# Layer 2 of a four-layer network: expert routing by masks and products, and the next expert's rows turned between the up and the down products

## The chip, the cores and the metric

The kernel runs on one core of a Trainium2 chip. The metric is the time of one execution on the device, in microseconds (us), as the median of several runs. Five engines work side by side, each on its own list of instructions: TensorE (PE in the trace; PEld is its loading of the stationary operand), VectorE (DVE), ScalarE (ACT), GpSimd (POOL) and SyncE (SP). They wait for each other through semaphores. Transfers (DMAs) are issued by SyncE, ScalarE or GpSimd and carried out by 16 DMA engines.

## The reference

Four layers in turn, each `x = x + ffn(cond(x))` over 4096 tokens (8 sequences of 512) of 256 values. In layer 2, which the change touches, the recurrent part gives rows h after a layer norm, and the feed-forward part is a mixture of 7 experts (E = 7) with room for 732 rows each (CAP = 1.25 x 4096 x 2 / 7, rounded up), beside an expert that all tokens share:

```
logits = h @ Wr
top_vals, top_idx = jax.lax.top_k(logits, TOP_K)            # TOP_K = 2
gates = jax.nn.softmax(top_vals, axis=-1)
idx = top_idx.T.reshape(-1)                                 # all first choices, then all second ones
onehot = jax.nn.one_hot(idx, E_ROUTED, dtype=jnp.int32)
pos = jnp.sum(jnp.cumsum(onehot, axis=0) * onehot, axis=-1) - 1
keep = pos < CAPACITY
xe = jnp.zeros((E_ROUTED, CAPACITY, D), h.dtype).at[idx, pos_c].set(h[tok], mode='drop')
ye = jnp.einsum('ecf,efd->ecd', jax.nn.silu(xe @ W1) * (xe @ W3), W2)
out_slots = ye[idx, pos_c] * (gat * keep)[:, None]          # gathered back, two per token, added
```

The place of a token in its expert is thus a running count: over the first choices of all tokens in the order sequence by sequence, then over the second choices.

## The kernel before

The program runs stage by stage (`run_stage`): a recurrent scan and a feed-forward part for each of four layers. Tokens lie in the order t * 8 + b, in 32 tiles (NT) of 128 partitions; 8 groups (GROUPS) have 4 tiles each. `layer2_scan` leaves the normed rows in SBUF as `h_rows` (hN) and the router's scores as `scores`, and adds the shared expert. `l2_ffn` (L1649) is the function that changes. It has three blocks, and all engines meet between two blocks.

**Routing block (L1673 to L1824).** GpSimd fills a tile `zeros` of 122 partitions (RP) and 256 columns (L1709). SyncE writes it with one transfer of 122 x 42 runs of 1 KB over the whole of `expert_in` (L1703) in memory, and waits for it (L1705). VectorE finds the two best experts of each token (L1757, L1760), and makes 0/1 `masks`, 128 x 512 (L1766). For the count it needs the tokens in sequence along one partition: a loop over the 8 groups has TensorE turn the masks (L1735) and VectorE copy them into `one_T`, 8 partitions, in order of sequence and time (L1779). One scan of 8192 elements counts (L1784). A second loop copies the counts back (L1789), has TensorE turn them (L1742), and picks the count of the token's own expert (L1793, L1798). Then come `goes` (L1808), the row of expert_in for each choice, or one out of bounds where the expert is full, and `comes` (L1810) and `gate` (L1811) for the way back. GpSimd waits for the zeroing, and for each group for VectorE's copies of indices and rows (`fill`, L1814 and L1817), and then scatters: 64 indirect transfers (L1721), each of 128 rows of 1 KB, two per tile.

**Expert block (L1827 to L1939).** A loop over 7 experts, its tiles single. SyncE issues for the first expert rows (L1852, 122 partitions x 6 x 1 KB), W1, W3 (L1854, L1855) and W2 (L1858), 1 MB each. For each further expert rows, W1 and W3 follow once the up products of the present one are done, W2 once its down products are. TensorE, per expert: turns the rows, 12 transposes (L1877), with VectorE copying them to `rowsT` (L1929, 4 copies; the second half of the transposes waits for the copies of the first); the up products in 16 steps of 8 records, 366 columns each (L1890); the down products, 48 matmuls of 256 columns, 96 records (L1900). ScalarE takes the sigmoid (L1912), VectorE makes `silu` (L1935) and `hid` (L1938); ScalarE copies `y` (L1917) and issues its transfer to `expert_out` (L1919).

The order on TensorE comes from the code alone:

```
with pe.Fori(0, E) as e:
    pe.wait_ge(s_rows, e * 16 + 16)
    ... 12 transposes ...
    pe.wait_ge(s_w13, e * 32 + 32)
    ... up products ...
    pe.wait_ge(s_w2, e * 16 + 16)
    pe.wait_ge(hid_ready, e * UP + UP)
    ... down products ...
```

**Combine block (L1942 on).** Gathers two rows per token from expert_out and adds them with their gates; unchanged.

Of the kernel before, what the change touches and what calls it, by code (L numbers as in the profile page):

```python
# [14 lines left out]
P = 128  # L15
# [1633 lines left out]
def l2_ffn(nc, sem, xT, ident, hN, scores, out, a):  # L1649
# [14 lines left out]
    with ExitStack() as ctx:  # L1664
# [4 lines left out]
        goes, comes = sb("goes", [P, NT, 2], U32), sb("comes", [P, NT, 2], U32)  # L1669

        with ExitStack() as inner:
# [3 lines left out]
            def ps(n, s):  # L1676
                return inner.enter_context(nc.psum_tensor(f"l2r_ps_{n}", s, F32))

            iota_e, first = sb("iota_e", [P, E8]), sb("first", [P, E8])
            top, idx, idx_f = sb("top", [P, NT, 8]), sb("idx", [P, NT, 8], U32), sb("idx_f", [P, NT, 2])  # L1680
            masks = sb("masks", [P, NT, 2, E8])
            d1, e1, s1 = sb("d1", [P, NT]), sb("e1", [P, NT]), sb("s1", [P, NT])
            one_T = sb("one_T", [E8, 2, B, T])
            count = sb("count", [E8, 2, B, T])
            count_s = sb("count_s", [E8, 2, GROUP])
            pos, base, keep, tmp = (sb(n, [P, NT, 2]) for n in ("pos", "base", "keep", "tmp"))
            prod = sb("prod", [P, TILES, 2, E8])
            goes_s = sb("goes_s", [P, 2, 2 * TILES], U32)
            send = sb("send", [P, 2, TILES, D])
            zeros = sb("zeros", [RP, D])  # L1690
            r_ps, o_ps = ps("r", [P, GROUP]), [ps(f"o{j}", [E8, GROUP]) for j in range(2)]
            names = ("consts", "zeroed", "zero_ready", "exp_in", "expd", "dve_c", "dve_d", "masked", "one_pre",
                     "one_ready", "counted", "cnt_staged", "cnt_pre", "cnt_used", "placed", "passed")
            (consts, zeroed, zero_ready, exp_in, expd, dve_c, dve_d, masked, one_pre, one_ready, counted, cnt_staged,
             cnt_pre, cnt_used, placed, passed) = (sem(f"l2r_{n}") for n in names)

            send_ready, sent = ([sem(f"l2r_{n}{p}") for p in range(2)] for n in ("send_ready", "sent"))
            block = inner.enter_context(nc.Block())

            @block.sync  # L1700
            def _(sp):
                sp.wait_ge(zero_ready, 1)
                sp.dma_start(xe.rearrange("(j p) d -> p j d", p=RP),  # L1703
                             zeros[:].unsqueeze(1).broadcast_to([RP, E * RT, D])).then_inc(zeroed, 16)
                sp.wait_ge(zeroed, 16)  # L1705

            @block.gpsimd
            def _(pool):
                nc.gpsimd.memset(zeros[:], 0.0).then_inc(zero_ready, 1)  # L1709
                nc.gpsimd.iota(iota_e[:], pattern=[[1, E8]], base=0, channel_multiplier=0,  # L1710
                               allow_small_or_imprecise_dtypes=True).then_inc(consts, 1)
                nc.gpsimd.iota(first[:], pattern=[[CAP, E8]], base=0, channel_multiplier=0,
                               allow_small_or_imprecise_dtypes=True).then_inc(consts, 1)
                pool.wait_ge(zeroed, 16)
                with pool.Fori(0, GROUPS // 2) as i:
                    for p in range(2):
                        pool.wait_ge(send_ready[p], i + 1)
                        carry(pool, passed)
                        for t in range(TILES):
                            for j in range(2):  # L1720
                                nc.gpsimd.indirect_dma_start(  # L1721
                                    out=xe, out_offset=bass.IndirectOffsetOnAxis(
                                        ap=goes_s[:, p, 2 * t + j:2 * t + j + 1], axis=0),
                                    in_=send[:, p, t, :], in_offset=None, bounds_check=ROWS - 1,
                                    oob_is_err=False).then_inc(sent[p], 16)
                for p in range(2):
                    pool.wait_ge(sent[p], GROUPS // 2 * (2 * TILES * 16))
# [26 lines left out]
            def _(dve):  # L1754
                ch = Chain(dve, dve_c)
                for t in range(NT):
                    last = nc.vector.max(top[:, t, :], scores[:, t, :])  # L1757
# [61 lines left out]
                for p in range(2):  # L1819
                    fill(p, p)  # L1820
# [640 lines left out]
```

## Time and profile before

| | us |
|---|---|
| median of 3 runs | 5717.36 |
| lowest, highest | 5716.53, 5729.44 |
| profiled execution, its own time | 5721.61 |
| its span in the trace | 5719.9 |
| routing block up to the first scatter | 3117.5 to 3228.8 of the span |
| scatters, to the start of the expert block | to 3317.8 |
| experts' products | 3344.4 to 3814.4 |
| mean granted TensorE clock over the span | 0.742 of 2.4 GHz |

All places in the trace are us from the start of the span. The 1.7 us between the span and the time lie around the program and stay as they are. The page gives TensorE 4727.6 us busy, 83% of the span, VectorE 2503.7, ScalarE 1576.7 and GpSimd 609.6. These are means over stages with different limits, so the parts below are read by stretch. A matmul of this kernel in float32 stands in the trace as two records. "Idle before" names the time an engine waited and who ended it; "issue" there means that the profile shows nobody who did.

### The profile page before, as it was taken

To read this page: it belongs to the slowest core of one execution; us is meant where nothing else is said; L and a number is where in the kernel's file an instruction comes from. 1 tells how busy PE (TensorE), PEld (TensorE's weight loads), DVE (VectorE), ACT (ScalarE), POOL (GpSimd) and SP (SyncE) were. 2 spreads that over 40 slices of the span, in tenths; PEclk is the share of its full clock that TensorE was granted. 3 is DMA by queue.
4 is the path that set the end of the run, shared out by engine and by line. 5 is a ranking of instruction groups with operands and counts; after the bars stand their busy time and mean duration, and the time that the engine had idled before them with its cause. 6 is when DMAs were issued, how large, how long until landed. Compare 5 with 4: busy or idle time off the path is not lost. (4 is left out here: it accounts for less than half of the span.)

```text
span 5719.9 us, 207392 instructions
## 1 busy us (share of the span) xinstructions
PE 4727.6 (83%) x84926; PEld 3971.0 (69%) x84934; DVE 2503.7 (44%) x13908; ACT 1576.7 (28%) x9151; POOL 609.6 (11%) x593
## 2 busy tenths in 40 slices
PE   6775568999999998699998269965999999998566
PEld 5774147888888887588886246644888888887233
DVE  1114854455555553244444222225555555555211
ACT  2221222333333332122221011101444444443111
POOL 0000000111111112100010310013000000000144
PEclk6555665899999999699999579985555555555788
DMA  0000010344334445300000122222000000000243
GB/s 35 3 2 17 0 47 3 119 139 137 126 132 147 138 139 180 128 2 2 2 2 10 52 69 65 65 59 86 4 4 4 4 4 4 4 4 4 72 88 75
DMA packets 140979, 311.43 MB, mean 54 GB/s; under 512 B 17508, under 2 KB 109956, under 8 KB 124506
## 3 DMA queue, kind: packets, MB, share of 16 engines
q0 software_dynamic: 41856, 188.63, 10.6%
q1 hardware_dynamic: 93128, 104.96, 5.9%
q8 instruction: 681, 11.16, 0.8%
q10 hardware_dynamic: 5138, 5.25, 0.3%
q14 instruction: 176, 1.44, 0.1%
HBM read 238.61 MB, written 63.71 MB: 53 GB/s over the span
## 5 line engine op out<-in xcount | busy, mean ns | idle before, releaser
L319 PE MATMUL l_ifg<-l_hi,l_wp 128*128 128x8 f16 x12288 | 559.5, 169 | 38.8 <-issue 32.5
L319 PE MATMUL l_ifg<-l_lo,l_wp 128*128 128x8 f16 x12288 | 566.8, 169 | 3.3 <-DVE l_lo L413 3.3
L319 PEld LDWEIGHTS l_ifg<-l_hi,l_wp 128*128 128x128 f16 x12288 | 450.8, 105 | 142.2 <-DVE l_hi L408 104.0
L319 PEld LDWEIGHTS l_ifg<-l_lo,l_wp 128*128 128x128 f16 x12288 | 460.7, 105 | 4.7 <-DVE l_lo L413 4.7
L362 ACT ACTIVATE l_s_if<-l_ifg 128x16 f32<-128x16 f32 x1024 | 189.4, 185 | 698.2 <-PE l_ifg L319 636.1
L1017 PE MATMUL l_ps_h<-l_rowsT,l_wbuf 128*128 128x128 f32 x1920 | 343.3, 298 | 23.3 <-issue 15.6
L397 DVE TENSOR_TENSOR l_fc<-l_s_if,l_cell 128x8 f32<-128x8 f32 x1024 | 172.0, 168 | 395.7 <-ACT l_s_if L362 395.7
L298 PE MATMUL l_ifg<-x_T,l_wx 128*128 (+1 forms) x792 | 302.2, 487 | 21.9 <-DVE l_wx L382 21.9
L1027 PE MATMUL l_ps_y<-l_wbuf,l_hid 128*128 128x256 f32 x960 | 299.4, 408 | 8.0 <-DVE l_y L1233 8.0
L1017 PEld LDWEIGHTS l_ps_h<-l_rowsT,l_wbuf 128*128 128x128 f32 x1920 | 271.3, 196 | 34.4 <-issue 19.7
L118 PE MATMUL l_pre<-l_hi,l_wp 128*128 128x8 f16 x4096 | 196.2, 171 | 105.8 <-ACT l_hi L211 105.8
L1611 DVE TENSOR_TENSOR l_lo<-l_ring,l_hi 128x16 f16<-128x16 f32 x512 | 111.8, 218 | 378.8 <-ACT l_ring L1555 373.6
L118 PEld LDWEIGHTS l_pre<-l_hi,l_wp 128*128 128x128 f16 x4096 | 165.0, 107 | 144.9 <-ACT l_hi L211 138.3
L234 DVE TENSOR_TENSOR l_lo<-l_ring,l_hi 128x16 f16<-128x16 f32 x512 | 89.8, 175 | 397.8 <-ACT l_ring L212 397.8
L319 PE MATMUL l_o<-l_hi,l_wp 128*128 128x8 f16 x4096 | 263.3, 168 | 0.0
L319 PE MATMUL l_o<-l_lo,l_wp 128*128 128x8 f16 x4096 | 263.3, 168 | 0.0
L1315 DVE TENSOR_TENSOR l_rh_hi<-l_r,l_ring 128x16 f16<-128x16 f32 x512 | 90.0, 176 | 370.0 <-ACT l_r L1133 365.5
L1554 ACT ACTIVATE l_hi<-l_ps_pre 128x16 f16<-128x16 f32 x512 | 94.3, 184 | 535.3 <-PE l_ps_pre L118 535.3
L1101 ACT ACTIVATE l_hid<-l_ps_h,l_wbuf 128x128 f32<-128x128 f32 x480 | 176.5, 368 | 205.9 <-PE l_ps_h L1017 181.4
L371 ACT ACTIVATE l_tc<-l_cell 128x8 f32<-128x8 f32 x1024 | 214.3, 209 | 62.0 <-DVE l_cell L402 12.7
L319 PEld LDWEIGHTS l_o<-l_hi,l_wp 128*128 128x128 f16 x4096 | 230.7, 104 | 0.0
L319 PEld LDWEIGHTS l_o<-l_lo,l_wp 128*128 128x128 f16 x4096 | 230.7, 104 | 0.0
(400 smaller groups left out, 11203.2 us busy)
## 6 DMA issues: line engine op xcount, KB each, us to landing
l2e_w<-in_L_ffn_W_dram SPq DMA_DIRECT2D x21, 1024.0 KB, 13.5
l_rows<-l_expert_in SPq DMA_DIRECT2D x120, 128.0 KB
l_expert_out<-l_y SPq DMA_DIRECT2D x120, 128.0 KB
l3e_w<-in_L_ffn_w_dram SPq DMA_DIRECT2D x48, 256.0 KB, 3.5
expert_in<-l2r_zeros SPq DMA_DIRECT2D x1, 5124.0 KB
l2e_rows<-expert_in SPq DMA_DIRECT2D x7, 732.0 KB
expert_out<-l2e_y ACTq DMA_DIRECT2D x7, 732.0 KB
x_T<-in_xT_dram SPq DMA_DIRECT2D x1, 4096.0 KB, 13.4
```

The costliest lines, as they stand in the source:

```text
L118: last = nc.tensor.matmul(out, w[:, part, k, cols], state[:, k], start=False, stop=True, skip_group_check=True)
L298: nc.tensor.matmul(out, wx[:, k, cols(g, m)], xT[:, k, bass.ds(base, COLS)], start=first, stop=False, skip_group_check=True)
L319: last = nc.tensor.matmul(sums(p, g, m)[:, at:at + B], wp[:, part, k, cols(g, m)], state[j][:, k], start=False, stop=True, skip_group_chec ...
L362: nc.scalar.activation(s_if[m][:], pre_ifg[p][m][:, I_:F_ + 1, at:at + B], ACT.Sigmoid, scale=back).then_inc(if_done[m], 1)
L371: nc.scalar.activation(tc[m][:], cell[m][:], ACT.Tanh).then_inc(tc_done[m], 1)
L397: nc.vector.tensor_tensor(fc[m][:], s_if[m][:, F_], cell[m][:], ALU.mult)
L1017: last = nc.tensor.matmul(h_ps[c % 2][:, 0:P], wbuf[m % 3][:, k * H + c * P:k * H + (c + 1) * P], rowsT[:, m % 2, k, :], start=(k == 0), s ...
L1027: last = nc.tensor.matmul(y_ps[:], hid[:, m % 2, c, :], wbuf[m % 3][:, AT_W2 + c * D:AT_W2 + (c + 1) * D], start=(c == 0), stop=(c == HC - 1))
L1101: nc.scalar.activation(hid[:, m % 2, c, :], h_ps[c % 2][:, 0:P], ACT.Relu, bias=wbuf[m % 3][:, AT_B1 + c:AT_B1 + c + 1]).then_inc(hid_read ...
L1315: nc.vector.tensor_tensor(rh_hi, r[:], prev, ALU.mult).then_inc(rh_hi_ready, 1)
L1554: nc.scalar.activation(hi[:], src, ACT.Tanh, scale=back).then_inc(hi_ready, 1)
L1611: nc.vector.tensor_tensor(lo[:], ring[:, p, :, at:at + B], hi[:], ALU.subtract).then_inc(lo_ready, 1)
```

## The change

In `l2_ffn` alone:

- The count is made another way. The masks, 128 x 512, stay as they are. Two products with constant 0/1 matrices give, for each tile, the number of tokens of the same sequence in the tile (`same`, into t_ps) and that of those before it (`lower`, into r_ps). VectorE adds up over the tiles with one scan of 512 elements per partition, and two small products (`earlier`, `every`, 16 columns) add what the sequences before and the first choices hold. Both loops over groups, `one_T` and `count` are gone.
- The zeroing has the same bytes and the same 122 partitions, but each partition writes, for each of 7 experts, one run of 6 KB (`zeros` is now 122 x 1536).
- GpSimd scatters without a loop, straight from `h_rows` and `goes`, after one wait for `goes`.
- The weight tiles are double, stand outside the blocks, and the weights of experts 0 and 1 are issued in the routing block behind the zeroing.
- `rows` and `rowsT` are double. The loop over experts is written out. Rows of expert e + 1 are turned (TensorE and VectorE) after the up products of expert e and ahead of its down products.

```
+        w1, w3, w2 = sb("w1", [P, 2, KC, F]), sb("w3", [P, 2, KC, F]), sb("w2", [P, 2, FC, D])
...
-            zeros = sb("zeros", [RP, D])
+            zeros = sb("zeros", [RP, RT * D])
...
                 sp.wait_ge(zero_ready, 1)
-                sp.dma_start(xe.rearrange("(j p) d -> p j d", p=RP),
-                             zeros[:].unsqueeze(1).broadcast_to([RP, E * RT, D])).then_inc(zeroed, 16)
+                sp.dma_start(xe.rearrange("(e p t) d -> p e (t d)", p=RP, t=RT),
+                             zeros[:].unsqueeze(1).broadcast_to([RP, E, RT * D])).then_inc(zeroed, 16)
+                for e in range(2):
+                    load_w13(sp, e)
+                    load_w2(sp, e)
                 sp.wait_ge(zeroed, 16)
...
                 pool.wait_ge(zeroed, 16)
-                with pool.Fori(0, GROUPS // 2) as i:
-                    for p in range(2):
-                        pool.wait_ge(send_ready[p], i + 1)
...
+                pool.wait_ge(placed, 1)
+                carry(pool, passed)
+                for t in range(NT):
+                    for j in range(2):
+                        nc.gpsimd.indirect_dma_start(
+                            out=xe, out_offset=bass.IndirectOffsetOnAxis(ap=goes[:, t, j:j + 1], axis=0),
+                            in_=hN[:, t, :], in_offset=None, bounds_check=ROWS - 1,
+                            oob_is_err=False).then_inc(sent, 16)
...
+                pe.wait_ge(masked, 1)
+                nc.tensor.matmul(t_ps[:], same.rearrange("p t b -> p (t b)"), m, start=True, stop=True)
+                nc.tensor.matmul(r_ps[:], lower.rearrange("p t b -> p (t b)"), m, start=True,
+                                 stop=True).then_inc(ranked, 1)
+                pe.wait_ge(of_b_ready, 1)
+                nc.tensor.matmul(b_ps[:, 0, :], earlier[:], of_b[:], start=True, stop=True)
+                nc.tensor.matmul(b_ps[:, 1, :], every[:], of_b[:], start=True, stop=True).then_inc(b_pre, 1)
...
+                ch.link(nc.vector.tensor_tensor_scan(run.rearrange("p r t -> p (r t)"), flat, flat, 0.0,
+                                                     ALU.add, ALU.max))
...
+                for e in range(E):
+                    if e >= 2:
+                        sp.wait_ge(ab_pre, (e - 1) * UP)
+                    sp.dma_start(rows[:, e % 2], xe[e * CAP:(e + 1) * CAP, :].rearrange("(t p) d -> p t d", p=RP)
+                                 ).then_inc(s_rows[e % 2], 16)
+                    if e >= 2:
+                        load_w13(sp, e)
+                        sp.wait_ge(y_pre, (e - 1) * RT)
+                        load_w2(sp, e)
...
+                turn(0)
+                for e in range(E):
                     pe.wait_ge(rowsT_ready, e * 4 + 4)
...
                             last.then_inc(ab_pre, 1)
-                    pe.wait_ge(s_w2, e * 16 + 16)
+                    if e + 1 < E:
+                        turn(e + 1)
+                    pe.wait_ge(s_w2[e % 2], e // 2 * 16 + 16)
...
@block.vector, at the end of each expert's products
+                    if e + 1 < E:
+                        turn(e + 1)
```

The two places at which instructions move, as the program lists them. First SyncE's list in layer 2, from the zeroing on, before:

```order
L1703 DMA expert_in<-l2r_zeros 122x42x256
...
L1852 DMA l2e_rows<-expert_in 122x6x256
L1854 DMA l2e_w<-in_L_ffn_W_dram 128x2x1024
L1855 DMA l2e_w<-in_L_ffn_W_dram 128x2x1024
L1858 DMA l2e_w<-in_L_ffn_W_dram 128x8x256
```

and now:

```order
L1711 DMA expert_in<-l2r_zeros 122x7x1536
L1674 DMA l2f_w<-in_L_ffn_W_dram 128x2x1024
L1675 DMA l2f_w<-in_L_ffn_W_dram 128x2x1024
L1678 DMA l2f_w<-in_L_ffn_W_dram 128x8x256
...
L1844 DMA l2e_rows<-expert_in 122x6x256 x3
```

The weights of two experts (the second set reads the same and is left out) now stand behind the zeroing and ahead of the rows.

Second, TensorE's list at the border between two experts. Before, the loop's last instructions and, after the branch, its first:

```order
L1890 MATMUL l2e_ps_a<-l2e_rowsT,l2e_w 128x366 x2
L1890 MATMUL l2e_ps_b<-l2e_rowsT,l2e_w 128x366 x2
L1900 MATMUL l2e_ps_y<-l2e_w,l2e_hid 122x256 x16
...
L1870 COMPARE_AND_BRANCH
```

and now, with the first instructions of the next expert behind:

```order
L1876 MATMUL l2e_ps_a<-l2e_rowsT,l2f_w 128x366 x2
L1876 MATMUL l2e_ps_b<-l2e_rowsT,l2f_w 128x366 x2
L1860 MATMUL l2e_ps_t<-ident,l2e_rows 128x122 x12
L1888 MATMUL l2e_ps_y<-l2f_w,l2e_hid 122x256 x48
L1876 MATMUL l2e_ps_a<-l2e_rowsT,l2f_w 128x366 x2
L1876 MATMUL l2e_ps_b<-l2e_rowsT,l2f_w 128x366 x2
```

The twelve transposes have moved from behind the down products to ahead of them. VectorE's four copies to rowsT (L1917 now) stand behind the last `hid` of the expert.

## Rows read from the trace of the kernel before

**Rows 1.** Busy time by stretch: length, PE, PEld, DVE, ACT, POOL, clock, DMA share, GB/s

```profile
3117.50:3221.80 104.30, 43.56 (x192) 34.81 (x192) 52.95 (x173) 1.51 (x2) 0.51 (x3) 0.51 0.13 48
...
3228.80:3317.80 89.00, 0.00 (x0) 0.00 (x0) 5.27 (x12) 0.01 (x1) 62.76 (x64) 0.50 0.16 55
...
3344.40:3814.40 470.00, 443.65 (x1640) 305.93 (x1640) 132.71 (x248) 69.12 (x153) 0.00 (x0) 0.98 0.20 60
```

**Rows 2.** Waits, routing block: engine, line waited for, total us, times, longest

```profile
POOL expert_in L1721 <- issue: 130.0, 64, 110.8
...
SPq L1672 <- DMA expert_in<-l2r_zeros: 109.5, 1, 109.5
```

**Rows 3.** DMA queues from 3119 to 3219 us: packets, MB, share of 16 engines

```profile
DMA packets 4720, 4.84 MB, mean 48 GB/s; under 512 B 0, under 2 KB 4719, under 8 KB 4719
...
q1 hardware_dynamic: 4719, 4.83, 13.6%
```

**Rows 4.** DMA queues from 3 to 12 us (load of x_T, 128 partitions)

```profile
DMA packets 232, 3.80 MB, mean 422 GB/s; under 512 B 0, under 2 KB 0, under 8 KB 0
```

**Rows 5.** Groups of instructions on DVE, routing block: busy us, mean ns, idle before

```profile
L1784 DVE TENSOR_TENSOR_SCAN l2r_count<-l2r_one_T 8x8192 f32<-8x8192 f32 x1 | 17.2, 17211 | 0.0
...
L1760 DVE FIND_INDEX8 l2r_idx<-l2r_top,scores 128x8 uint32<-128x8 f32 x32 | 4.4, 161 | 0.0
...
L1766 DVE TENSOR_TENSOR l2r_masks<-l2r_iota_e,l2r_idx_f 128x512 f32<-128x512 f32 x1 | 0.7, 693 | 0.0
```

**Rows 6.** Timeline from `goes` to the first up product: start us, us, engine

```profile
3219.86 0.22 DVE L1808 TENSOR_TENSOR l2f_goes<-l2r_tmp,l2r_base 128x64 uint32<-128x64 f32 x1
...
3228.87 1.20 POOL L1721 DMA_INDIRECT expert_in<-l2r_send,l2r_goes_s  x1 [110.81 <-issue]
...
3309.87 0.97 POOL L1721 DMA_INDIRECT expert_in<-l2r_send,l2r_goes_s  x1 [0.30 <-issue]
3317.78 0.26 SPq L1852 DMA_DIRECT2D l2e_rows<-expert_in  x1
...
3339.56 2.99 PE L1877 MATMUL l2e_ps_t<-ident,l2e_rows 122*128 122x122 f32 x12 [122.88 <-DMA l2e_rows<-expert_in]
...
3344.42 2.81 PE L1890 MATMUL l2e_ps_a<-l2e_rowsT,l2e_w 128*128 128x366 f32 x4 [1.87 <-DMA l2e_w<-in_L_ffn_W_dram]
```

**Rows 7.** Timeline of PE at the first border, and at the fourth

```profile
3387.49 20.95 PE L1900 MATMUL l2e_ps_y<-l2e_w,l2e_hid 128*122 128x256 f32 x96 [1.80 <-DVE l2e_hid L1938]
3408.28 0.79 PE L1877 MATMUL l2e_ps_t<-ident,l2e_rows 122*128 122x122 f32 x6
...
3412.47 2.70 PE L1890 MATMUL l2e_ps_a<-l2e_rowsT,l2e_w 128*128 128x366 f32 x4 [2.10 <-DMA l2e_w<-in_L_ffn_W_dram]
...
3416.72 1.39 PE L1890 MATMUL l2e_ps_a<-l2e_rowsT,l2e_w 128*128 128x366 f32 x4
...
3616.21 1.50 PE L1890 MATMUL l2e_ps_a<-l2e_rowsT,l2e_w 128*128 128x366 f32 x4 [1.79 <-DMA l2e_w<-in_L_ffn_W_dram]
...
3618.77 1.39 PE L1890 MATMUL l2e_ps_a<-l2e_rowsT,l2e_w 128*128 128x366 f32 x4
```

**Rows 8.** DVE: the last hid of expert 0, and the copies to rowsT

```profile
3386.80 0.54 DVE L1938 TENSOR_TENSOR l2e_hid<-l2e_ps_b,l2e_silu 128x366 f32<-128x366 f32 x1
...
L1929 DVE COPY l2e_rowsT<-l2e_ps_t 128x366 f32<-128x366 f32 x28 | 14.0, 535 | 177.9 <-PE l2e_ps_t L1877 177.8
```

**Rows 9.** Busy time by stretch while the first expert's weights are loaded

```profile
3333.00:3338.00 5.00, 0.00 (x0) 0.00 (x0) 0.00 (x0) 0.00 (x0) 0.00 (x0) 0.50 1.06 246
3338.00:3343.00 5.00, 2.96 (x12) 2.09 (x12) 2.03 (x4) 0.00 (x0) 0.00 (x0) 0.50 1.00 333
```

**Rows 10.** A memset on POOL in the last layer: busy us, mean ns

```profile
L2108 POOL MEMSET l3r_wg_pad<- 128x2048 f32 x1 | 1.8, 1794 | 0.0
```

**Rows 11.** Timeline: the last expert's output is issued, the next block begins

```profile
3815.02 0.24 ACTq L1919 DMA_DIRECT2D expert_out<-l2e_y  x1
3832.79 0.17 DVE L2009 COPY l2c_comes_s<-l2f_comes 128x8 uint32<-128x8 uint32 x1 [39.46 <-PEq L1827]
```

More of the change, by code:

```diff
@@ L1677, in ps @@
                 return inner.enter_context(nc.psum_tensor(f"l2r_ps_{n}", s, F32))
+            JE = 2 * E8
             iota_e, first = sb("iota_e", [P, E8]), sb("first", [P, E8])
+            ones, later, row_b = sb("ones", [P, P]), sb("later", [P, P]), sb("row_b", [P, B])
+            same, lower, b_lower, b_first = (sb(n, s) for n, s in (("same", [P, P // B, B]), ("lower", [P, P // B, B]),
+                                                                   ("b_lower", [P, B]), ("b_first", [P, 1])))
+            every, earlier = sb("every", [P, P]), sb("earlier", [P, P])
             top, idx, idx_f = sb("top", [P, NT, 8]), sb("idx", [P, NT, 8], U32), sb("idx_f", [P, NT, 2])
@@ L1729, in _ @@
+                pool.wait_ge(sent, NT * 2 * 16)
             @block.tensor
             def _(pe):
[L1731 to L1737 removed]
@@ L1738, in _ @@
-                with pe.Fori(0, GROUPS) as g:
-                    pe.wait_ge(cnt_staged, g + 1)
-                    for t in range(TILES):
-                        for j in range(2):
-                            last = nc.tensor.matmul(r_ps[:, (2 * t + j) * E8:(2 * t + j + 1) * E8],
-                                                    count_s[:, j, t * P:(t + 1) * P], ident[0:E8, 0:E8],
-                                                    start=True, stop=True)
-                    last.then_inc(cnt_pre, 1)
+                m = masks.rearrange("p t j e -> p (t j e)")
@@ new lines, in _ @@
+                ch.link(nc.vector.tensor_tensor(base_in, m, spread(first[:], 2 * NT), ALU.mult))
+                ch.link(nc.vector.tensor_reduce(base.rearrange("p t j -> p (t j)"), base_in, AX_X, ALU.add))
+                dve.wait_ge(b_pre, 1)
+                ch.link(nc.vector.tensor_tensor(base_b[:], b_ps[:, 0, :], before[:, :, 0], ALU.subtract))
+                ch.link(nc.vector.tensor_tensor(base_b[:, E8:], b_ps[:, 1, 0:E8], base_b[:, E8:], ALU.add))
+                ch.link(nc.vector.tensor_tensor(off[:], before[:], along(base_b[:], NT), ALU.add))
@@ L1907, in _ @@
                 act.nop().then_inc(y_out, 16)
-                with act.Fori(0, E) as e:
+                for e in range(E):
                     for f in range(FC):
@@ L1924, in _, with turn @@
             def _(dve):
-                with dve.Fori(0, E) as e:
+                def turn(e):
                     for k in range(KC):
```

165 lines of the change are left out of this document (61 added, 104 removed).

## The prediction

> **What bounds the kernel now.** I first looked at which part of the run the change touches, with the busy time by stretch [rows 1]. The routing of layer 2 runs from 3117.5 us, its scatter from 3228.8 us, and the seven experts' products from 3344.4 to 3814.4 us. In the routing stretch no engine is the limit: VectorE is busy 53.0 of 104.3 us, TensorE 43.6. What does not stop is the DMA, at 48 GB/s. In the experts' stretch TensorE is busy 443.7 of 470.0 us, so 26 us can be had there without making it faster.
>
> Next, the waits [rows 2]. GpSimd, which issues the scatters, sat idle 110.8 us before the first, and SyncE waited 109.5 us for one transfer, the zeroing of expert_in. That wait starts at 3118.2 us and so ends at 3227.7 us. VectorE wrote the first destinations, `goes`, at 3219.9 us [rows 6]. So two chains end close together, and the zeroing ends last, by some 6 us after VectorE's copies. **A shorter counting chain alone is worth nothing here**: what counts is when the zeroing ends.
>
> The zeroing moves 5124 KB (5.247 MB) in runs of 1 KB. A stretch of 100 us holds 4.84 MB of it at 13.6% of 16 engines [rows 3]: it keeps 2.2 DMA engines busy, 24.2 GB/s on each of two. Other transfers with 128 partitions reach 422 GB/s [rows 4] and 333 GB/s [rows 9] with all 16. The zeroing and the load of an expert's rows have 122 partitions.
>
> Last, the timeline of TensorE at an expert's border [rows 7] and VectorE beside it [rows 8].
>
> **The change part by part, in us against the profiled 5721.6.**
>
> *The counting.* Both loops over groups go, with 16 + 16 copies of 8 partitions, and the scan of 8192 elements (17.2 us [rows 5]) becomes one of 512 (17.2 x 512/8192 = 1.1). Added are three waits on TensorE for four products, some eleven operations of 512 elements at 0.69 us [rows 5] (7.6 us) and a dozen small ones. Kept are the top-2 search (FIND_INDEX8 4.4 us [rows 5] and its MAX8) and the gates. I estimate the new chain at 27 us, so `goes` is ready near 3145 us. Even at three times that it ends before the zeroing. Cover: the zeroing. Without it this part would be worth about 80 us, which is a rival below. Term: 0.
>
> *The zeroing.* It is now 122 x 7 runs of 6 KB. Outermost are still 122 partitions on both sides, so I keep two engines. Per run: 1 KB at 24.2 GB/s is 42.3 ns [rows 3]; 16 KB (232 runs make 3.80 MB) at 422/16 = 26.4 GB/s is 621 ns [rows 4]. A straight line through both gives 235 ns for 6 KB, and 427 runs on each engine take 100.3 us instead of 108.4: -8. The memset ahead of it grows from 256 to 1536 columns; 2048 columns cost 1.79 us [rows 10], so 1536 cost about 1.3: +1. Term: **-7**. Bounds: -9 (26.4 GB/s) and +1 (24.2 GB/s). The Trainium skill, "DMA: Bandwidth & Descriptors", section on why a DMA increments its semaphore by 16, says that a transfer uses the largest number of engines up to 16 that divides the slowest dimension of both sides; for 122 that is 2. The trace agrees: 2.2 engines busy. By this rule the routing's 80 us stay hidden. The same page's specifications give about 27 GiB/s per engine; by that figure the zeroing would take an estimated 90.5 us and the sum would be 10 us lower.
>
> *Weights of experts 0 and 1 behind the zeroing*, six transfers of 1 MB (6.29 MB) on SyncE's queue. Nobody waits for SyncE there until the scatters end. They share DMA engines with the scatters, whose pitch is 1.278 us for 64 of them (3228.87 to 3309.87 [rows 6]). At 333 GB/s [rows 9] they need 19 us, and the scatters have 80. Bounds: 0 and +19 (all of it in front of GpSimd). I take **+1.5**, near 0, since the pitch is GpSimd's own time with DMA mostly idle. The scatters' source is now h_rows itself, which removes VectorE's staging copies; GpSimd never waited for them after the first.
>
> *The first expert.* From the issue of its rows (3317.78) to the first turn was 21.8 us, to the first up product 26.6 [rows 6]. The last expert's output, the same 732 KB over 122 partitions but alone in the queues, takes 17.8 us to the next stage's first operation [rows 11]; so without the weights behind it the rows should be ready 4 us sooner. The wait for weights after the turn goes, about 1.9 of the 4.9 us between turn and product, less the last copy. Term: **-5.5**; bounds -7.5 and -1.5.
>
> *The borders.* Now rows of e+1 are turned between up and down of e. At each of six borders the stretch from the end of down to the start of up goes: 3408.28 to 3412.47 = 4.2 us [rows 7]; the six last 3.9 to 4.2, together -24.2. Put in: TensorE can turn the first half at once, but its copies to rowsT stand on VectorE behind the last hid product (3386.80 + 0.54 = 3387.34 [rows 8]). Two copies at 0.54 us [rows 8] and the hops between the engines, then the last three transposes, 0.13 each (0.79 for six [rows 7]): down starts near 3389.0 instead of 3387.49, +1.5 each, +9. What is late next: nothing, rows e+1 were issued 60 us before and weights one expert before.
>
> *The clock at the borders.* After the old gap TensorE's granted clock fell to 1.2 GHz at five of six borders: the first eight matmul records of the up products took 3416.72 - 3412.47 = 4.25 us against 3618.77 - 3616.21 = 2.56 us where it did not [rows 7], 1.7 each. Those go: -8.5. The new border has 3.3 us with only the twelve transposes (1.6 us) between dense products, the old 4.2 us with the same; so some may fall again. Bounds: 0 and six (10.2). The old idle of 1.8 us ahead of down never made it fall, so I take half: +5.1. Term of both paragraphs: **-18.6**.
>
> Sum: -7 + 1.5 - 5.5 - 18.6 = **-29.6**, so 5721.6 - 29.6 = 5692.0. The profiled execution lies 4.2 us above the median of the three runs, 5717.36, and inside their spread of 12.9; I take off half: **5690**.
>
> **The rivals.**
>
> *A. The zeroing ends early.* If the larger runs spread over all engines (422 GB/s [rows 4]: 12 us) the counting chain decides, scatters start near 3146 instead of 3229, and 83 us go in place of the 7: 5690 - 76 = **5614**. Against it: every transfer with 122 partitions in the trace runs at 46 to 48 GB/s. Chance 0.06.
>
> *B. What is gained is given back to the queues.* The weights pass in front of the scatters (+17.5 beyond my term) or the clock falls at all six borders (+5): 5690 + 17.5 + 5 = **5712**, no measurable change. For it: the weights start just as the scatters do. Against: the stretch of the scatters had 16% of the DMA engines busy [rows 1]. Chance 0.11.
>
> *C. Slower: larger runs move slower on an engine.* Loads with runs of 4 KB moved 333 GB/s at a share of 1.00, 20.8 GB/s per engine, and 246 at 1.06 in the stretch before [rows 9], 15.4. At 15.4 the zeroing takes 170 us and all engines wait: 62 us more than now, so 5690 + 7 + 62 = **5759**. It turns the sum positive by over 0.3% from about 160 us (16.4 GB/s). Against: rows 4 have still larger runs at 26.4. Chance 0.05.
>
> **How the numbers follow.** A measurement of this kernel tells a change from none at about 0.3%, 17 us. The forecast has 0.78, A 0.06, B 0.11, C 0.05. Faster: forecast and A, 0.84; same: B, 0.11; slower: C, 0.05. Range: below, the zeroing's -9, no clock falls (-5), the first expert's -7.5 and a low median: 5674. Above, it reaches into B: 5710. What is left out is A, C and a part of B.
>
> **What would show it.** The zeroing still near 50 GB/s and 99 to 108 us long; GpSimd's first scatter near 3222; `goes` near 3145; first up product about 20 to 22 us after the rows' issue instead of 26.6; up follows down without a gap; down 3.3 us after up; six borders 63.5 to 65.5 us apart (before 66 to 68). I am wrong if the first scatter comes before 3215 or after 3235, if the scatters' pitch leaves 1.28 us, or if down starts more than 4 us after up.

## The result, and the profile after

The changed kernel takes **5647.83 us** (median of 4 runs, 5642.31 to 5649.72); the kernel before, beside it on the same chip, 5716.94 us. The ratio is **0.9874, 95% interval 0.9857 to 0.9891**: 69 us less. Predicted were 5690, in a range from 5674 to 5710. The direction was right and the time was not: it lies 26 us below the range. The profiled execution took 5646.69 us, its span is 5644.8; the profiled execution before had a span of 5719.9, so 75.1 us are to be found.

I laid the two traces side by side at five marks.

| stretch | before | after | difference |
|---|---|---|---|
| start to the memset of `zeros` | 3117.55 | 3117.72 | +0.2 |
| to the memset of layer 3's `l_cell` | 813.9 | 773.0 | -40.9 |
| to the first `l_fc` of the LSTM scan | 24.2 | 23.2 | -1.0 |
| to its last `l_fc` | 1313.2 | 1284.5 | **-28.7** |
| to the end (last layer) | 451.1 | 446.3 | -4.8 |

The marks are points at which every kernel here does the same thing; `l_fc` is a product that VectorE forms at each step of layer 3's scan. Layer 2, which is all that the change touches, gave 41 of the 75 us (29.6 were predicted). The rest lies in unchanged code.

First layer 2, in the order of the prediction. The two lines of GpSimd that answer to [rows 2] and [rows 6], timeline of the kernel after:

```profile
3117.72 1.38 POOL L1720 MEMSET l2r_zeros<- 122x1536 f32 x1 [34.18 <-POOLq L2375]
...
3220.27 1.20 POOL L1738 DMA_INDIRECT expert_in<-h_rows,l2f_goes  x1 [100.30 <-DMA expert_in<-l2r_zeros]
```

The zeroing still decides when the scatters start: GpSimd waits 100.3 us for it. From the zeroing's issue (3117.89 before, 3119.13 after) to the first scatter it was 111.0 us and is 101.1. VectorE writes `goes` at 3141.64 us, 78.6 us ahead of the first scatter. The new counting, groups of instructions on VectorE (busy us, mean ns, idle before), beside [rows 5]:

```profile
L1777 DVE FIND_INDEX8 l2r_idx<-l2r_top,scores 128x8 uint32<-128x8 f32 x32 | 4.4, 156 | 0.0
...
L1791 DVE TENSOR_TENSOR_SCAN l2r_run<-l2r_tot 128x512 f32<-128x512 f32 x1 | 1.2, 1224 | 0.0
```

The scan is down from 17.2 to 1.2 us. Busy time by stretch, counting, scatters and experts, with the columns of [rows 1]:

```profile
3117.70:3141.60 23.90, 4.64 (x8) 2.03 (x8) 17.71 (x123) 1.51 (x2) 2.25 (x7) 0.60 0.12 48
3220.20:3308.80 88.60, 0.00 (x0) 0.00 (x0) 0.00 (x0) 0.00 (x0) 62.47 (x64) 0.50 0.27 94
3331.00:3774.00 443.00, 432.02 (x1640) 302.85 (x1640) 132.07 (x248) 68.98 (x153) 0.00 (x0) 1.00 0.19 56
```

The second line shows the early weights: 94 GB/s beside the scatters, before 55. But not all of them are there. SyncE took 81.5 us over the issue of the first weight transfer (from 3119.50), and from 3201 us on the weights ran beside the end of the zeroing, 191 GB/s between 3200 and 3220 us; about 2.8 of their 6.3 MB had landed when the scatters began (an estimate: 3.77 MB moved from 3200 to 3219 us, less the zeroing's 50 GB/s). The prediction had them start with the scatters. The scatters' pitch stayed at 1.28 to 1.29 us. The third line holds the same 1640 matmul records as the third of [rows 1] in 443 us instead of 470, at a granted clock of 1.00 instead of 0.98. The first expert and its border on TensorE, timeline, beside [rows 6, 7]:

```profile
3327.38 2.99 PE L1860 MATMUL l2e_ps_t<-ident,l2e_rows 122*128 122x122 f32 x12 [190.42 <-DMA l2e_rows<-expert_in]
...
3331.00 2.81 PE L1876 MATMUL l2e_ps_a<-l2e_rowsT,l2f_w 128*128 128x366 f32 x4 [0.63 <-DVE l2e_rowsT L1917]
...
3371.97 0.79 PE L1860 MATMUL l2e_ps_t<-ident,l2e_rows 122*128 122x122 f32 x6
3374.29 0.98 PE L1860 MATMUL l2e_ps_t<-ident,l2e_rows 122*128 122x122 f32 x6 [1.53 <-DVE l2e_rowsT L1917]
3375.11 20.89 PE L1888 MATMUL l2e_ps_y<-l2f_w,l2e_hid 128*122 128x256 f32 x96
...
3395.83 0.47 PE L1876 MATMUL l2e_ps_a<-l2e_rowsT,l2f_w 128*128 128x366 f32 x1
```

The rows were issued at 3308.84, so the first turn comes 18.5 us and the first up product 22.2 us behind it (before 21.8 and 26.6). At the border the first six transposes run at once, TensorE waits 1.53 us for VectorE's copies, down starts 3.1 us after the turn began, and up follows down without a pause. ("Up" and "down" are the up and the down products, the "turn" the twelve transposes.) The border's turns lie 63.22 us apart, each of them; before they lay 66.1 to 68.1 apart. The first up products run at full clock behind all six borders.

Now the unchanged code. In the LSTM scan of layer 3, TensorE runs a loop of 16 turns. Its waits in the kernel before (view of waits: total us, times, longest):

```profile
PE l_ifg L319 <- issue: 32.5, 15, 2.6
```

In the kernel after, this row doesn't exist. "Issue" is time in which TensorE waited for nothing that the profile shows. One of the 15, timeline of the kernel before, is the jump from the end of the loop to its start:

```profile
4115.95 0.77 PE L298 MATMUL l_o<-x_T,l_wx 128*128 x2
4116.52 0.31 PE L301 MATMUL l_o<-l_ones,l_b 96*128 96x128 bf16 x1
4118.80 0.48 PE L319 MATMUL l_ifg<-l_hi,l_wp 128*128 128x8 f16 x12 [1.97 <-issue]
```

It recurs each 82.3 us. What the instruction queue q8 brought in the scan, before (3960 to 5260 us) and after (3920 to 5190 us): packets, MB, share of 16 engines:

```profile
q8 instruction: 284, 4.65, 1.4%
```

```profile
q8 instruction: 268, 4.39, 1.4%
```

That is one packet of 16 KB fewer in each turn. The experiments had to settle whether these 29 us belong to the change.

### The profile page after: what moved, and what is told of

Same layout as the page of the kernel before. It is cut to its first block and busy times, and to the rows that moved or that the text cites. A ratio compares the mean times of both kernels' runs of the same rounds, so it can differ in the third digit from the quotient of the medians.

```text
span 5644.8 us, 206200 instructions
## 1 busy us (share of the span) xinstructions
PE 4681.8 (83%) x84750; PEld 3937.8 (70%) x84750; DVE 2460.2 (44%) x13849; ACT 1573.0 (28%) x9151; POOL 610.8 (11%) x597
## 3 DMA queue, kind: packets, MB, share of 16 engines
q10 hardware_dynamic: 5138, 5.25, 0.3%
```

## The experiments

**Theory.** The scan's stall is one of instruction fetch at the loop's jump back, and hangs on where TensorE's loop lies in its program. By a count in the compiled programs 2,779 instructions more stand ahead of that loop after the change, since it writes seven experts out in place of loops. The loop itself has 4,294 instructions and draws 17 packets of 16 KB a turn where it doesn't stall, some 253 instructions a packet; I took a block of 256, and 2,779 is 10 x 256 + 219. **Rival** (rival 2 in the expectations): something that layer 2's new code leaves behind. To shift the loop I put 8 to 236 drains ahead of the wait in which TensorE stands idle 21.9 us before the scan:

```diff
+            for _ in range(219):
+                pe.drain()
             pe.wait_ge(scaled, 1)
```

**b_pad8.** 

> The kernel before, with 8 drains more in TensorE's program ahead of layer 3's LSTM scan, put before a wait in which TensorE stands idle for 21.9 us, so that they cost nothing by themselves. Layer 2 is untouched. Theory (code placement): the scan's 15 back edges cost 2 us each in the kernel before and nothing in the changed kernel because TensorE's code ahead of the loop got longer; in the compiled program the loop's first instruction is TensorE's no. 66,814 (labels not counted), 2 ahead of a multiple of 256, and the stall is that of a loop whose first instructions are the last of a 16 KB block. With 8 more the loop begins 6 instructions behind that multiple: the stalls go, time 5717 - 29 = 5688 us. Rival 1 (another origin of the blocks): the place within the block is not known from the count alone, and 8 instructions shift nothing that matters: 5717 us, 15 stalls of 2 us. Rival 2 (not code placement at all, but something that layer 2's new code leaves behind, such as the clock or the memory layout): 5717 us here and with every other padding.

Measured: 0.9992 (0.9982 to 1.0001), the scan 1311.1 us, stalls and 284 packets as before. So the loop's start is not 2 instructions ahead of a block's end, as the bare count had it. This run leaves both rivals standing.

**b_pad219.** 

> The kernel before, with 219 drains more in TensorE's program at the same idle place ahead of the LSTM scan. The changed kernel has 2,779 TensorE instructions more ahead of that loop, which is 10 x 256 + 219: so here the loop stands at the same place within a 256-instruction block as in the changed kernel. Theory (code placement): no stall at the 15 back edges, the scan takes 1287 us instead of 1316, and the last layer behind it 442.5 instead of 447.2 us if that is placement too: 5717 - 29 = 5688 us, or 5683 with the last layer. Rival 2 (not code placement): 5717 us, stalls of 2 us at the 15 back edges. A cost of the drains themselves would show between the layer's start and its first product.

Measured: 5688.78 us, **0.9934 (0.9918 to 0.9951)**. The stalls are gone, 268 packets. The scan's first `l_fc` and last, from the view of tile `l_cell` (min, median, max ns, first and last start), before and here:

```profile
L397 DVE TENSOR_TENSOR l_fc<-l_s_if,l_cell x1024: 160/168/169, 3955.6 to 5268.8; 128x8 f32<-128x8 f32 x171
```

```profile
L399 DVE TENSOR_TENSOR l_fc<-l_s_if,l_cell x1024: 160/167/169, 3957.0 to 5236.3; 128x8 f32<-128x8 f32 x171
```

The scan takes 1279.3 us instead of 1313.2, with instructions that do nothing. That is 5 us less than in the changed kernel (1284.5), whose other engines' programs have shifted too: the second instruction queue brings 95 packets there and 80 here. Whether those are the 5 us was not tried. The last layer took 451.3 us as before, so the 4.8 us there are not due to the place of TensorE's code.

**a_pad37.** 

> The changed kernel, with 37 drains more in TensorE's program at the idle place ahead of the LSTM scan. 219 + 37 = 256, so the loop stands again at the place within a block that it has in the kernel before. Theory (code placement): the 15 stalls of 2 us come back and the time is 5648 + 29 = 5677 us, which is then what the change itself is worth (5717 - 5677 = 40 us); with the last layer's 4.7 us, 5682. Rival 2: 5648 us, no stalls.

Measured: 5688.09 us, **0.9938 (0.9921 to 0.9955)** of the kernel before. The stalls and the 284 packets are back. The scan's `l_fc` in the changed kernel and here, and the wait here:

```profile
L397 DVE TENSOR_TENSOR l_fc<-l_s_if,l_cell x1024: 159/167/170, 3914.0 to 5198.5; 128x8 f32<-128x8 f32 x171
```

```profile
L399 DVE TENSOR_TENSOR l_fc<-l_s_if,l_cell x1024: 161/167/169, 3919.6 to 5232.7; 128x8 f32<-128x8 f32 x171
PE l_ifg L321 <- issue: 34.1, 18, 2.6
```

The scan takes 1313.1 us instead of 1284.5. What the change is worth with the loop where it was: 5725.6 - 5688.1 = 37.5 us, by the interval 26 to 45. Rival 2 is out: layer 2's new code is all there, and the stalls with it.

What about the place decides was still open. **b_pad128.** 

> The kernel before, with 128 drains more at the idle place ahead of the LSTM scan. So far the stall is there with 0 and 8 more (and in the changed kernel with 37 more), not there with 219 more; where it is, the instruction queue q8 brings 284 packets of 16 KB in the scan (18 for each of 16 turns), where it isn't, 268 (17 a turn). The loop's body is 4,294 instructions, 16.8 packets of 256: it lies over 17 or over 18 of them, by where it begins. Theory (count of blocks): at 128 more it must still lie over 18 (only 57 of the 256 places give 17, and 219 more is one of them), so 284 packets and a stall of 2 us at each of 15 back edges. Rival (only places near the end of a block stall): no stalls, 1280 us for the scan.

Measured, one run: 284 packets, scan 1307.8 us, waits of 2.0 us each.

```profile
PE l_ifg L321 <- issue: 30.0, 15, 2.4
```

So the stall is not confined to places near the end of a block.

**b_pad192.** 

> The same with 192 drains more, 27 fewer than where the stall was gone. Theory (count of blocks): packets and stalls go together, 284 with stalls of 2 us or 268 without; which of the two the known places do not tell. Against the theory would speak 284 packets without stalls, or 268 with them.

Measured, one run: 5691.74 us, no stalls, 268 packets, scan 1278.8 us. Packets and stalls went together, as the count of blocks has it. They would also if the hint were simply in time over some range of places, which is the second reading from here on.

```diff
-            with hinted_loop(nc, pe, PAIRS) as i:
+            with pe.Fori(0, PAIRS) as i:
```

> The changed kernel, with the LSTM scan's loop on TensorE without its hint on the back edge (the loop is otherwise the same and begins at the same place, over 17 blocks of instructions). 
Measured, one run: scan 1317.0 us (1284.5 with the hint), so 2.2 us more for each of 15 jumps; the view of waits has 2.7 us at each:

```profile
PE l_ifg L319 <- issue: 40.3, 15, 3.0
```

The queue brought 18 packets a turn here too, at the very place that needed 17 with the hint. So an 18th packet need not mean that the loop lies over 18 blocks. Three more paddings and the hint's counterpart in the kernel before told the two readings apart.

**b_pad154.** 

> The kernel before, with 154 drains more at the idle place ahead of the LSTM scan. Free of the stall so far: 192 and 219. Theory (body over 17 or 18 blocks): at most 57 neighbouring places are free, 219 - 154 = 65 is wider, so here each of the 15 back edges stalls for 2 us, with 284 packets: 5718 us. Rival (the hint is in time at a wider range of places): no stall, 268 packets, 5688 us.

Measured, one run: 5724.62 us, stalls, scan 1313.9 us.

**b_pad173.** 

> The same with 173 drains more. By itself either theory allows both; together with 236 more it tells them apart: 236 - 173 = 63 is wider than 57, so by the theory of 17 or 18 blocks not both can be free of the stall. By the rival both may be.

Measured, one run: 5692.25 us, no stalls, scan 1277.3 us.

**b_pad236.** 

> The same with 236 drains more, 20 short of a whole block, which would be the kernel before again. Theory (17 or 18 blocks): stalls here, or at 173 more, or at both. Rival: free here and at 173 more.

Measured, one run: 5695.75 us, no stalls, scan 1280.0 us. Paddings of 173 and of 236 are both free of the stall, and are 63 apart, where by the theory of 17 or 18 blocks no free places could lie over 57 apart: that theory has fallen.

**b_nohint.** 

> The kernel before, with no hint on the back edge of TensorE's LSTM loop. In the changed kernel the same edit made 15 stalls of 2.7 us where there were none. If the hint does nothing at a place that stalls, the scan stays at 1314 us with stalls of 2.2 us. If it does something there too (it shortens the fetch, but not enough), the stalls grow to 2.7 us, and the scan to 1321 us.

Measured, one run: 5746.51 us, scan 1338.9 us, waits of up to 4.0 us. The expected 1321 was too low, but the sign is that of the second reading: by the scan's length the hint saves 1.7 us a jump even where 2.3 remain.

The scan by the place of its loop (first to last `l_fc`, the kernel before unless named):

| drains added | 0 | 8 | 128 | 154 | 173 | 192 | 219 | 236 | none, no hint |
|---|---|---|---|---|---|---|---|---|---|
| scan, us | 1313.2 | 1311.1 | 1307.8 | 1313.9 | 1277.3 | 1278.8 | 1279.3 | 1280.0 | 1338.9 |

The queue brought 268 or 269 packets at the four free places, 283 or 284 at the four others, and 299 in b_nohint. So a hinted jump back costs this loop either about 2 us or nothing, by its place. That the cost is an instruction fetch is what the place, the packets and the hint point to together. Why the range 173 to 236 is the good one was not found, nor whether the place counts modulo 256 in general: two pairs fit that, 0 and a_pad37 (11 x 256 further on), and 219 and the changed kernel (10 x 256). The Trainium skill, "Runtime: NRT & Kernel Launch", section on instruction fetch mechanics, says that instructions come in blocks of 16 KiB (256 of them) and that a taken branch whose target isn't in the window held forces a fetch before execution goes on. The trace agrees: 16 KB a packet, and 2 to 4 us at the jump. The runs add that with the hint all of it can be hidden.

**The terms of layer 2.**

**a_zero84.** The buffer's 5124 rows are 84 x 61; 84 partitions write 61 rows each:

```diff
-            zeros = sb("zeros", [RP, RT * D])
+            zeros = sb("zeros", [84, D])
-                sp.dma_start(xe.rearrange("(e p t) d -> p e (t d)", p=RP, t=RT),
-                             zeros[:].unsqueeze(1).broadcast_to([RP, E, RT * D])).then_inc(zeroed, 16)
+                sp.dma_start(xe.rearrange("(p t) d -> p t d", p=84),
+                             zeros[:].unsqueeze(1).broadcast_to([84, ROWS // 84, D])).then_inc(zeroed, 16)
```

> The changed kernel, with the buffer zeroed by 84 partitions in runs of 61 rows x 1 KB instead of 122 partitions in runs of 6 rows, 7 times. Theory: the zeroing takes 100 us at 53 GB/s because its source stands on 122 partitions, which share few DMA engines: 13% of the 16 engines' time is 2 engines. 84 is 14 x 6, so 14 engines would share the 5.25 MB: 5.25 MB at some 25 GB/s an engine are 15 us. Then the counting bounds the first scatter: goes was ready at 3141.6 us, 78.7 us ahead of the first scatter at 3220.3; the time falls by 70 to 78 us, to 5570 to 5578 us, plus or minus what the shift in POOL's and SP's code does. Rival (the write of the buffer in device memory is the bound, not its source): still 100 us, 5648 us.

Measured: 5582.29 us, **0.9748 (0.9731 to 0.9764)**. The view of DMA while only the zeroing runs, in the changed kernel (3119 to 3150 us) and here (3119 to 3131 us):

```profile
DMA packets 259, 1.59 MB, mean 51 GB/s; under 512 B 0, under 2 KB 0, under 8 KB 258
...
q1 hardware_dynamic: 258, 1.59, 12.3%
```

```profile
DMA packets 2606, 2.68 MB, mean 223 GB/s; under 512 B 0, under 2 KB 2605, under 8 KB 2605
...
q1 hardware_dynamic: 2605, 2.67, 78.9%
```

On average 12.6 engines are busy in place of 2. GpSimd waits 28.8 us instead of 100.3, and still for the zeroing; `goes` is ready 7.0 us earlier. Little of this wait is due to the weights behind the zeroing, as b_zero84 shows, where none follow. Layer 2 is 72 us shorter. The counting that the change removed was worth nothing only because of the zeroing.

**b_zero84.** The same edit in the kernel before. 

> The kernel before, zeroed by 84 partitions in runs of 61 x 1 KB instead of 122 partitions in 42 runs of 1 KB; all else, the old counting too, stays. Theory (two chains to the first scatter): in the kernel before the zeroing ends 110.8 us after its issue, and the old counting has its last index ready at 3221.7 us, only 7.2 us ahead of the first scatter at 3228.9; so the time falls by 6 to 8 us, to 5710, though the same edit took 72 us out of layer 2 of the changed kernel. That would show that the change's new counting removed 80 us that the zeroing then hid. Rival (the old counting's own steps were slowed by the zeroing's transfers, since its staging goes through DMA too): the counting ends earlier as well, and the time falls by 20 us or more.

Measured: 0.9992 (0.9982 to 1.0001). Timeline of GpSimd here:

```profile
3114.99 0.31 POOL L1709 MEMSET l2r_zeros<- 84x256 f32 x1 [34.18 <-POOLq L2382]
...
3220.25 1.20 POOL L1721 DMA_INDIRECT expert_in<-l2r_send,l2r_goes_s  x1 [104.75 <-DVE l2r_send L1817]
```

From the memset to the first scatter it is 105.3 us instead of 111.3, now behind VectorE. The 6 us are there in the trace; the whole run's interval (10 us less to 1 us more) can't tell them from nothing. SyncE's wait for the zeroing alone, from the view of waits, where [rows 2] had 109.5:

```profile
SPq L1672 <- DMA expert_in<-l2r_zeros: 25.5, 1, 25.5
```

Most of the 5.25 MB went at 256 GB/s (3117.0 to 3134.5 us); in the last 5.5 us (3136.5 to 3142.0) only 21% of the engines' time was busy, at 59 GB/s, so a few engines ended late. The rival is out, for the old counting was not held up by the zeroing's transfers: `goes` comes 102.4 us after the memset here, 102.3 in the kernel before. To the first scatter, the zeroing spread out gives 6.0 us by itself, the change (short counting, 6 KB runs) 8.8, and both 81.3.

**a_turn_late.** The turn of e+1 on TensorE moved behind down(e), all buffers left double:

```diff
-                    if e + 1 < E:
-                        turn(e + 1)
                     pe.wait_ge(s_w2[e % 2], e // 2 * 16 + 16)
...
                         last.then_inc(y_pre, 1)
+                    if e + 1 < E:
+                        turn(e + 1)
```

> The changed kernel, with the turning of the next expert's rows put back on TensorE behind the down products (the double buffers, and the number of instructions, stay). Theory: at each of 6 borders TensorE again waits for the last y, turns with VectorE copying between, and starts the up products 4.1 us after the first turn as in the kernel before, instead of putting the turn into the wait for the last hid; the period of an expert goes from 63.2 to 66.7 us, the whole from 5648 to 5669. Rival (most of what the borders gave came from the double-buffered rows and weights, that is from transfers that no longer start at the border): the period grows by under 1.5 us, 5655 us. If TensorE's clock falls behind the longer pauses as in the kernel before, 8 us more.

Measured: 5665.97 us, 0.9892 (0.9875 to 0.9908), against the change's 0.9874 (0.9857 to 0.9891). The intervals overlap, so the reading goes by the trace. The border, timeline:

```profile
3400.28 0.79 PE L1860 MATMUL l2e_ps_t<-ident,l2e_rows 122*128 122x122 f32 x6
3401.39 0.98 PE L1860 MATMUL l2e_ps_t<-ident,l2e_rows 122*128 122x122 f32 x6 [0.32 <-DVE l2e_rowsT L1917]
3402.99 1.50 PE L1876 MATMUL l2e_ps_a<-l2e_rowsT,l2f_w 128*128 128x366 f32 x4 [0.63 <-DVE l2e_rowsT L1917]
```

The turns are 64.94 us apart. From turn to up it is 2.7 us where [rows 7] had 4.2 with 2.10 us of waiting for weights, and the clock doesn't fall: the first products take 1.50 us, not 2.70. The period went from 66.1 to 68.1 down to 64.94 by the double buffers, and from there to 63.22 by the turn's new place. Neither expectation was met (66.7, or under 1.5 more than 63.2), and the rival came nearer: the buffers gave more than the turn, 2.7 us of the 4.4 a border.

**a_w_late.** The first two experts' weights loaded behind the rows again:

```diff
-                for e in range(2):
-                    load_w13(sp, e)
-                    load_w2(sp, e)
...
-                    if e >= 2:
-                        load_w13(sp, e)
+                    load_w13(sp, e)
+                    if e >= 2:
                         sp.wait_ge(y_pre, (e - 1) * RT)
-                        load_w2(sp, e)
+                    load_w2(sp, e)
```

> The changed kernel, with the first two experts' weights loaded where the later ones are (behind the rows, in the expert stage) and no longer queued behind the zeroing, beside the scatters. Theory: the early weights are what takes the first up product from 26.6 to 22.2 us behind the rows' issue, since rows (0.75 MB) and 3 to 6 MB of weights no longer share the queues; late, the first turn comes 21 to 22 us behind the issue instead of 18.5, and the first up product 26 us behind it: +4 us, less up to 1.5 us that the scatters gain without weights beside them: 5648 + 3 = 5651 us. Rival (the 18.5 us are the rows' own transfer, from 122 partitions, and the weights hardly matter): first turn still 18.5 us behind the issue, the products then wait for the weights, +1 us or less.

Measured: 5658.32 us, 0.9886 (0.9871 to 0.9901). The first turn is 21.5 us and the first up product 26.5 us behind the rows' issue (3311.92), as the theory had them. From the memset to the last scatter it is 183.2 us (3120.82 to 3304.06), with the early weights 183.3, and GpSimd waits 100.3 us for the zeroing in both: the weights cost neither the zeroing nor the scatters anything. By its intervals the run can't be told from the change; the trace's marks can.

**best.** a_zero84, and rows and outputs moved as 112 + 10 partitions:

```diff
-                    sp.dma_start(rows[:, e % 2], xe[e * CAP:(e + 1) * CAP, :].rearrange("(t p) d -> p t d", p=RP)
-                                 ).then_inc(s_rows[e % 2], 16)
+                    for a, b in ((0, 112), (112, RP)):
+                        sp.dma_start(rows[a:b, e % 2],
+                                     xe[e * CAP:(e + 1) * CAP, :].rearrange("(t p) d -> p t d", p=RP)[a:b]
+                                     ).then_inc(s_rows[e % 2], 16)
```

(and likewise for `y`, with waits counted in 32). 

> The changed kernel with three transfers spread over more DMA engines: the zeroing from 84 partitions (as before: 28.8 us instead of 100.3), each expert's rows loaded as 112 + 10 partitions instead of 122, and each expert's output stored as 112 + 10. Theory (a transfer on 122 partitions runs on 2 of 16 engines, 112 on 16, 10 on 10): the rows' issue to the first turn falls from 18.5 to some 5 us, and the last output's issue to the combine's start from 18.0 to some 5 us: 12 to 13 us each, on top of the 66 to 74 that the zeroing gave: 5648 - 72 - 25 = 5551 us, ratio to the kernel before 0.970. Rival (these two waits are mostly fixed cost, or the first up product waits for the first weights instead): 3 us each or less, 5570 us. TensorE's number of instructions is the changed kernel's, so the scan should stay without stalls.

Measured: 5560.19 us, **0.9714 (0.9701 to 0.9728)**, 2.9% under the kernel before. Timeline of TensorE, and of the last output's issue and the first gather:

```profile
3239.33 2.99 PE L1862 MATMUL l2e_ps_t<-ident,l2e_rows 122*128 122x122 f32 x12 [106.52 <-DMA l2e_rows<-expert_in]
```

```profile
3689.95 0.82 ACTq L1910 DMA_DIRECT2D expert_out<-l2e_y  x2
...
3696.09 1.45 POOL L1976 DMA_INDIRECT l2c_got<-expert_out,l2c_comes_s  x1 [469.41 <-DVE l2c_comes_s L2005]
```

From the rows' issue (3233.57) to the turn: 5.8 us instead of 18.5. From the output's issue to the first gather: 6.1 instead of 19.1. The Trainium skill, "DMA: Bandwidth & Descriptors", section on why a DMA increments its semaphore by 16, has the largest number up to 16 that divides the slowest dimension as the number of engines; by it 84 (14 x 6) gives 14 engines and 112 (16 x 7) gives 16. The traces fit: 12.6 engines were busy on average in the zeroing, and 13.5 in the 6 us behind the rows' issue here, where the changed kernel had 2.0.

## Why the prediction missed

| step | predicted | measured |
|---|---|---|
| counting | 0 | 0: `goes` 78.6 us early |
| zeroing | -7 | -8.6 (first scatter 3228.87 to 3220.27) |
| weights beside the scatters | +1.5 | -0.3 (last scatter -8.9) |
| first expert | -5.5 | -4.5 (first up product -13.4 in all) |
| borders | -18.6 | -26.8 (last y -40.2 in all) |
| LSTM scan | none | -28.7 |
| last layer and the rest | none | -6.2 |

- **The failed step is one that the sum didn't have.** It took for granted that stages whose code isn't touched keep their time. The change lengthened TensorE's program, and a loop that runs from 700 us later on came to a place where its 15 stalls vanish. b_pad219 takes 34 us out of the kernel before and a_pad37 puts 29 back: shown. The view of waits of the kernel before had the row, 32.5 us in 15 pieces, and I passed over it as none of the change's. None of the signs that the prediction named for being wrong appeared (first scatter 3220.3, pitch 1.28, down 3.1 us after the turn): they all looked at layer 2, and the larger miss lay outside it.
- **The borders were mis-sized**: 26.8 us for 18.6, with the mechanism right. Most of it is the clock: I put half of six clock falls (+5.1) into the new border, and there was none. The delay ahead of down was too large as well. Before, the last up record stands at 3384.29 (records of four at a pitch of 1.23 us, so the next place was 3385.52) and down at 3387.49, 1.97 us behind that place:

```profile
3384.29 1.39 PE L1890 MATMUL l2e_ps_b<-l2e_rowsT,l2e_w 128*128 128x366 f32 x4
```

  After, the turn stands at that place and down 3.14 us behind it: 1.2 us more a border and not 1.5, 7.0 us for the 9. The last us is small change: up and down without the pause between them run 0.10 and 0.07 us a border faster, and the gaps that went were 24.3 us and not 24.2. a_turn_late splits the period's 4.4 us a border in 2.7 for the buffers (weights and clock) and 1.7 for the turn.
- **The counting and the zeroing on two engines** held: the zeroing was to get 8.1 us shorter and got 9.9 shorter, its memset 1.1 longer for 1; `goes` came at 3141.6 for 3145. That both the forecast transfer and GpSimd's wait read 100.3 is partly chance, as the wait starts 0.8 us behind the issue. Each of the two engines moved about 26 GB/s, so the 90.5 us of the other estimate did not come. Rival A's mechanism did not occur, but its price for the cover was near: with the zeroing spread out, the first scatter came at 3148 us for 3146. Rival C has a slip: by its own sum the kernel is 0.3% slower from a zeroing of about 145 us on, not 160. Nothing hangs on it.
- **The weights** cost the scatters nothing (+1.5 was too much), and a_w_late shows the reason of the first expert's term: late, they are in the rows' way. That term was 1 us too large: the rows came 3.2 us sooner for 4, and the step from turn to up 1.2 us shorter.
- **Layer 2 alone** gave 41 us in the trace; the change with the loop in its old place 37.5 us. -29.6 was low by 8 to 11 us, most of it the borders (8.2). With the loop in its old place the time would have been some 5679 us (5716.9 - 37.5, an estimate), inside the range, and that term still too small.
- **The last layer's** -4.8 us are not due to the place of TensorE's code: padded to the free place, the kernel before took 451.3 us. With the same source it took 446.3 to 453.8 us over all these runs (446.3 to 450.7 in the changed kernel and its variants). Where the profiled run of after stands in that spread has no shown cause.

## What to carry to other kernels

A change to a long program moves all the code behind it: compare the stages that it doesn't touch as well, look for equal "issue" waits at a loop's period, and price the change with a padding that puts the loop back in its old place. Before you call a part of a change worthless because a transfer covers it, ask what the transfer's own limit is: here the partition count of the zeroing (122 = 2 x 61) held 72 us of the changed kernel, and 6 of the kernel before. Of two chains that end close together, shorten both: one alone gave 6 to 9 us here, both 81.

## What the runs showed of the hardware

- A jump back in TensorE's program cost this loop (4,294 instructions by the count in its program) nothing or 1.9 to 2.3 us with its hint, and 2.2 or 4.0 us without (the scan's length over the free one's, by 15), by where the loop lay; of the paddings tried, 173 to 236 were free, 0 to 154 were not.
- One transfer of 5.25 MB from 122 partitions held its waiting engine 109.5 us (SyncE, 1 KB runs) and 100.3 us (GpSimd, 6 KB runs); from 84 partitions in 1 KB runs 25.5 us (SyncE, b_zero84), and 28.8 us (GpSimd, a_zero84) with 6.3 MB of weights behind it. Over 25.5 us that is 206 GB/s, on 14 engines 14.7 GB/s each (an estimate), where two engines had moved 24 each.
- In the kernel before, TensorE waited 0.32 us inside the turn and 1.8 to 2.1 us behind it at each border, and its clock fell to 1.2 GHz behind five of the six; with 0.32 and 0.63 us (a_turn_late), or 1.53 us inside the turn and none behind it (the changed kernel), it fell behind none.
- The mean granted clock of whole runs stood at 0.74 in some and at 0.79 in others with no difference in time that could be seen: of 13 runs of the kernel before, seven at 0.74 have a mean of 5724.8 us and six at 0.79 one of 5726.2.
